# Gate and up weights kept as bare four-bit values, their scales put on the sums in PSUM, and the pair products' high parts moved to GpSimd

**Trace summary.** The page is one execution under the profiler, slowest core; times in us unless marked ns, Lnnn a source line. Parts: engine busy times, 40 slices in busy tenths (PEclk is TensorE's granted clock), DMA queues, the critical chain, the costliest instruction groups (busy, mean ns, idle before and its releaser), DMA issues.

```text
span 1099.5 us, 16452 instructions
## 1 busy us (share of the span) xinstructions
PE 997.6 (91%) x5864; PEld 589.5 (54%) x5864; DVE 804.4 (73%) x1339; ACT 352.1 (32%) x586; POOL 422.5 (38%) x487
## 2 busy tenths in 40 slices
PE   0244598999999999999999999999999999999997
PEld 0123477555555555455555555555555555555484
DVE  4999999688866897488856897488857897575121
ACT  2202343333323433234333333234323343312121
POOL 3514454335354444235344444334434444400100
PEclk9956799999999999999999999999999999999999
DMA  4513011020101111110001111110101110100000
GB/s 119 114 41 74 20 40 30 21 58 30 30 21 48 30 30 39 53 37 29 30 20 48 31 32 36 60 30 29 30 26 57 32 32 19 39 1 1 20 20 19
DMA packets 29449, 40.56 MB, mean 37 GB/s; under 512 B 4856, under 2 KB 16760, under 8 KB 29368
## 3 DMA queue, kind: packets, MB, share of 16 engines
q1 hardware_dynamic: 29368, 39.47, 13.1%
HBM read 30.92 MB, written 8.54 MB: 36 GB/s over the span
## 4 chain that ended last, share of the span: by engine, by line
PE 83%; DVE 11%; issue 3%; DMA 1%; SPq 1%; POOL 0%; ACT 0%; DVEq 0%; ACTq 0%; POOLq 0%
PE conv L511 19%; PE up L520 6%; PE up L521 6%; PE up L519 6%; PE gate L519 6%; PE gate L520 6%; PE gate L521 6%; PE up L559 3%; PE up L558 3%; PE gate L558 3%; PE gate L559 3%; PE up L557 3%; PE gate L557 3%; PE turn_b L463 2%; PE turn_a L463 2%
## 5 line engine op out<-in xcount | busy, mean ns | idle before, releaser
L511 PE MATMUL conv<-pair_hi,t_in 128*128 128x288 f16 x1280 | 239.2, 295 | 44.3 <-DVE z L817 36.0
L823 DVE TENSOR_REDUCE o_cols<-z 128x128 f32<-128x1152 f32 x128 | 275.9, 2156 | 4.4
L290 POOL TENSOR_TENSOR pair<-c_cols 128x1024 f32<-128x1024 f32 x64 | 144.0, 2249 | 239.0 <-ACT c_cols L606 239.0
L511 PEld LDWEIGHTS conv<-pair_hi,t_in 128*128 128x128 f16 x1280 | 126.7, 100 | 103.9 <-DVE z L817 41.9
L809 DVE TENSOR_TENSOR z<-conv,q_cols 128x512 f32<-128x512 f32 x128 | 88.0, 687 | 104.3 <-PE conv L511 98.6
L298 POOL TENSOR_TENSOR pair_lo<-pair,pair_hi 128x1152 f16<-128x1152 f32 x64 | 153.9, 2423 | 4.4 <-ACT pair_hi L622 4.4
L519 PE MATMUL up<-xn_cols,w_gu 128*128 128x512 f16 (+1 forms) x396 | 141.3, 357 | 0.0
L520 PE MATMUL up<-xn_cols,w_gu 128*128 128x512 f16 (+1 forms) x396 | 141.3, 357 | 0.0
L521 PE MATMUL up<-xn_cols,w_gu 128*128 128x512 f16 (+1 forms) x396 | 141.3, 357 | 0.0
L519 PE MATMUL gate<-xn_cols,w_gu 128*128 128x512 f16 (+1 forms) x396 | 140.7, 355 | 0.3 <-DVE x L870 0.3
L520 PE MATMUL gate<-xn_cols,w_gu 128*128 128x512 f16 (+1 forms) x396 | 140.7, 355 | 0.0
(11 more groups left out here) (118 smaller groups left out, 1400.4 us busy)
## 6 DMA issues: line engine op xcount, KB each, us to landing
c_in<-ctx SPq DMA_DIRECT2D x64, 128.0 KB
x_in<-x SPq DMA_DIRECT2D x64, 128.0 KB
t_in<-toeplitz_taps SPq DMA_DIRECT2D x32, 256.0 KB, 3.3
out<-x SPq DMA_DIRECT2D x64, 128.0 KB
h<-gu_rows SPq DMA_DIRECT2D x6, 384.0 KB, 8.8
h<-dn_rows SPq DMA_DIRECT2D x4, 320.0 KB, 5.7
x<-gu_packed SPq DMA_DIRECT2D x1, 704.0 KB, 4.2
h<-gu_rows SPq DMA_DIRECT2D x2, 256.0 KB, 12.3
```

The source lines that it names most:

```text
L290: eng.tensor_tensor(pair32[:, g, 0:4 * HALF].rearrange("p g (d c) -> p g d c", d=4), spread(first, 0, 4), spread(first, 8, 4), ALU.mult).t ...
L511: mm = pe.matmul(conv_bank[:, half, 0:PAIRS], w, m[:, q % 2, 2 * b + half, :], start=(b == 0 and part == 0 and m is pair_hi), stop=(b == n ...
L823: dve.tensor_reduce(o_cols[:, q % 2, n, :].rearrange("p (g c) -> p g c", g=2), terms.rearrange("p g (s c) -> p g c s", s=SLOTS_Z), AX_X, A ...
```

**Old kernel.**

| what | value |
|---|---|
| median of 3 runs | 1100.26 us (1100.02 to 1100.3) |
| the profiled execution | 1101.33 us, span 1099.5 us |
| TensorE (PE) busy | 997.6 us, 91% |
| VectorE (DVE) busy | 804.4 us, 73% |
| GpSimd (POOL) busy | 422.5 us, 38% |
| ScalarE (ACT) busy | 352.1 us, 32% |
| chain that ended last | PE 83%, DVE 11%, issue 3% |

**Computes.**

```python
x = x + tanh(g_xattn) * attn(ctx, ctx, layernorm(x), taps, D, 8)
x = x + tanh(g_ffn)   * ffn(layernorm(x), gate_up_packed, gate_up_scales, down_packed, down_scales)

def attn(k, v, q, taps, D, head_dim):        # 32 heads of 8 channels, L = 512
    kv  = einsum('bhil,bhjl->bijhl', k, v)   # k is v: 36 of the 64 pairs differ
    out = causal_convolution(kv, taps) + kv * D
    return einsum('bijhl,bhil->bjhl', out, q)

def ffn(x, ...):                             # weights: FP4 value * f16 scale, one scale per 128 inputs and output
    gate, up = split(x @ w_gu.T)             # 512 -> 2 * 1408
    y = (silu(gate) * up) @ w_down.T         # 1408 -> 512
    return y / rms(y)
```

**Modification.** The gate and up weights are unpacked to bare four-bit values, exact in one f16 part, so each block of 128 inputs needs two products (weights by high rows, weights by low rows) in place of three. The scales go on the running sum: after block k (k = 0, 1, 2) ScalarE multiplies the PSUM bank in place by s[k]/s[k+1], one value for each output, and the next block is added to it; the last scale goes into the SiLU and into the product with up. So that TensorE needn't stand still, four tiles are in flight, one at each block. The down products are spread over four PSUM banks and interleaved. GpSimd computes the pair products a second time, with f16 output, as the high parts. `z` holds its terms in adjacent couples (5 slots of 2, one of them zero, in place of 9 slots).

```diff
-            def products(bank, steps):
-                for k, (sta, mov) in enumerate(steps):
-                    pe.matmul(bank, sta(0), mov(0), start=(k == 0), stop=False)
-                    pe.matmul(bank, sta(0), mov(1), start=False, stop=False)
-                    mm = pe.matmul(bank, sta(1), mov(0), start=False, stop=(k == len(steps) - 1))
+def steps_of(block):
+    return [(block - k, k) for k in range(LB - 1, -1, -1) if 0 <= block - k < GU]
...
+            def gate_up_step(grp, tile, k):
...
+                if k > 0:
+                    pe.wait_ge(step_scaled, grp.n * PER_GROUP + SCALED[tile, k - 1])
...
+                w = w_gu[:, k, tile * P:(tile + 1) * P]
+                pe.matmul(bank, w, xn_cols[:, grp.parity, 0, k, grp.columns()], start=(k == 0), stop=False,
+                          skip_group_check=(k > 0))
+                mm = pe.matmul(bank, w, xn_cols[:, grp.parity, 1, k, grp.columns()], start=False, stop=True,
+                               skip_group_check=(k > 0))
...
+            def rescale(grp, tile, k):
...
+                act.wait_ge(step_done, grp.n * PER_GROUP + SCALED[tile, k])
+                bank = pair_bank[u % 2][up][:, grp.columns()]
+                act.activation(bank, bank, ACT.Copy,
+                               scale=step_scale[:, k, up * IC + u:up * IC + u + 1]).then_inc(step_scaled, 1)
...
-            def pairs_high(grp, q, n):
...
-                act.activation(pair_hi[:, q % 2, 4 * n:4 * n + 4, :], pair32[:, 4 * n:4 * n + 4, :],
-                               ACT.Copy).then_inc(pairs_hi, 1)
+        def pairs_high(eng, grp, q, n):
+            if n == 0:
+                wait(eng, conv_done, (grp.head(q) - 1) * LB)
+            g = slice(4 * n, 4 * n + 4)
+            first = c_cols[:, g, 0:HALF]
+            eng.tensor_tensor(pair_hi[:, q % 2, g, 0:4 * HALF].rearrange("p g (d c) -> p g d c", d=4),
+                              spread(first, 0, 4), spread(first, 8, 4), ALU.mult).then_inc(pairs_hi, 1)
+            eng.tensor_tensor(pair_hi[:, q % 2, g, 4 * HALF:PAIRS], c_cols[:, g, 0:32], c_cols[:, g, 32:64],
+                              ALU.mult).then_inc(pairs_hi, 1)
...
-SLOTS_Z = 9
+SLOTS_Z = 5
...
                 dve.tensor_reduce(o_cols[:, q % 2, n, :].rearrange("p (g c) -> p g c", g=2),
-                                  terms.rearrange("p g (s c) -> p g c s", s=SLOTS_Z), AX_X,
+                                  z[:, n % 2].rearrange("p g (s c) w -> p g c s w", s=SLOTS_Z), AX_XY,
                                   ALU.add).then_inc(o_ready, 1)
...
+DOWN_AT = {22: (0, 0), 23: (0, 1), 24: (1, 0), 25: (1, 1), 26: (0, 2), 27: (1, 2), 28: (2, 0), 29: (2, 1),
+           30: (2, 2), 31: (3, 0), 32: (3, 1), 33: (3, 2)}
...
-            sp.wait_ge(rows_stored, 32)
-            for batch in range(len(GATE_BATCHES)):
-                spread_gate_scales(batch)
...
-                dve.wait_ge(gu_spread[batch], 32)
-                for part in range(2):
...
-                    dve.tensor_tensor(w_gu[:, part, :, cols].rearrange("p (t k) o -> p t k o", t=TB), values, both,
-                                      ALU.mult).then_inc(w_scaled, 1)
+                dve.tensor_scalar(w_gu[:, :, cols], w_gu[:, :, cols], 2.0 ** 14, None, ALU.mult).then_inc(w_scaled, 1)
```

More of the change, by code:

```diff
@@ L58 @@
 DOWN_PARTS = (range(0, 4), range(4, 8), range(8, IC))
+DOWN_AT = {22: (0, 0), 23: (0, 1), 24: (1, 0), 25: (1, 1), 26: (0, 2), 27: (1, 2), 28: (2, 0), 29: (2, 1),
+           30: (2, 2), 31: (3, 0), 32: (3, 1), 33: (3, 2)}
+SQUARE_AT = {27: 0, 28: 1, 31: 2, 34: 3}
+FINISH_AT = {28: 0, 29: 1, 32: 2, 35: 3}
+def steps_of(block):
+    return [(block - k, k) for k in range(LB - 1, -1, -1) if 0 <= block - k < GU]
+BLOCKS = GU + LB - 1
+SCALED = {}
+for _m in range(BLOCKS):
+    for _step in steps_of(_m):
+        if _step[1] < LB - 1:
+            SCALED[_step] = len(SCALED) + 1
+PER_GROUP = len(SCALED)
 TB = 2
@@ L71 @@
     SLOTS[_b + 5] += [("stats", _q + 2)]
-    SLOTS[_b + 6] += [("conv", _q, 3)]
+    SLOTS[_b + 6] += [("conv", _q, 3), ("rows", _q + 2)]
     if _q:
         SLOTS[_b + 3] += [("turn_out", _q - 1)]
+        SLOTS[_b + 4] += [("norm", _q - 1)]
         SLOTS[_b + 6] += [("turn_x", _q - 1)]
 SLOTS[30] += [("turn_out", QUAD - 1)]
+SLOTS[31] += [("norm", QUAD - 1)]
 SLOTS[33] += [("turn_x", QUAD - 1)]
@@ L197, in flamingo_block @@
         k_small = sb("k_small", [HEADS, 8], F32)
-        scales = sb("scales", [P, (GU + IC) * LB], F16)
-        scale_parts = sb("scale_parts", [P, 4, (GU + IC) * LB], F32)
-        scale16 = sb("scale16", [P, 2, (GU + IC) * LB], F16)
+        gate_scales = sb("gate_scales", [P, LB, GU], F16)
+        gate_zeros = sb("gate_zeros", [P, LB, GU], F32)
+        gate_s = sb("gate_s", [P, LB, GU], F32)
+        step_scale = sb("step_scale", [P, LB, GU], F32)
+        scales = sb("scales", [P, IC * LB], F16)
+        scale_parts = sb("scale_parts", [P, 3, IC * LB], F32)
+        scale16 = sb("scale16", [P, 2, IC * LB], F16)
         kp = silu_g[0:HEADS].rearrange("p a s -> p (a s)")[:, 0:P + L]
@@ L250, in flamingo_block @@
             sem("bits_done"), sem("w_scaled"), sem("scales_split"), sem("rows_stored"))
-        gu_spread = [sem(f"gu_spread{n}") for n in range(len(GATE_BATCHES))]
+        step_ready, step_done, step_scaled = sem("step_ready"), sem("step_done"), sem("step_scaled")
         dn_spread = sem("dn_spread")
@@ L370, in store @@
                                  x1[64 * half:64 * half + 64, grp.parity, q, :]).then_inc(stored[grp.parity], 16)
[L372 to L382, removed]
             def spread_down_scales():
@@ L415, in one_group @@
                                 load_factor(grp.next())
-                    if u >= 26 and (u - 26) % 3 == 0 and (u - 26) // 3 < len(tiles):
-                        store(grp.prev(), tiles[(u - 26) // 3])
+                    if FINISH_AT.get(u, QUAD) < len(tiles):
+                        store(grp.prev(), tiles[FINISH_AT[u]])
             first = static_group(0)
[L420 to L423, removed]
             load_c(first, LEAD)
             load_x(first, LEAD)
+            sp.dma_start(gate_scales[:, :, :], gu_scales).then_inc(scales_in, 16)
+            sp.dma_start(scales[:, :], dn_scales).then_inc(scales_in, 16)
+            sp.dma_start(ident[:, :], identity).then_inc(ident_in, 16)
             sp.dma_start(const[:, TANH_X:TANH_X + 1], g_xattn.partition_broadcast(P)).then_inc(small_in, 16)
@@ L536, in gate_or_up @@
                     pe.wait_ge(silu_done, f + u - 1)
[L537 to L540, removed]
+                bank = pair_bank[u % 2][up][:, grp.columns()]
[4 more added lines that the diff above has]
+                               skip_group_check=(k > 0))
+                if k < LB - 1:
+                    mm.then_inc(step_done, 1)
+                elif up:
+                    mm.then_inc(up_done, 1)
+                else:
+                    mm.then_inc(gate_done, 1)
             def down(grp, s, part):
@@ L549, in down @@
                         pe.wait_ge(h_ready, f + IC - 1)
+                    elif place == 2:
+                        pe.wait_ge(h_ready, f + IC)
                     else:
-                        pe.wait_ge(out_ready, grp.head(s) - 1)
+                        pe.wait_ge(out_ready, grp.head(s) - 2)
                 for c in DOWN_PARTS[part]:
@@ L554, in down @@
                         pe.wait_ge(h_lo, f + c + 1)
-                    bank = y_bank[place % 2][:, :]
+                    bank = y_bank[place][:, :]
                     rows = slice(s * P, s * P + P)
@@ L576, in one_group @@
                             turn_x(grp, q)
[L577 to L580, removed]
+                    if tiles and 0 <= u < BLOCKS:
+                        for tile, k in steps_of(u):
+                            gate_up_step(grp.prev(), tile, k)
+                    if tiles and u in DOWN_AT and DOWN_AT[u][0] < len(tiles):
+                        place, part = DOWN_AT[u]
+                        down(grp.prev(), tiles[place], part)
             pe.wait_ge(ident_in, 16)
@@ L645, in silu @@
                 act.activation(silu_g[:, u % 2, grp.columns()], pair_bank[u % 2][0][:, grp.columns()], ACT.Silu,
-                               scale=col(GATE_S)).then_inc(silu_done, 1)
+                               scale=step_scale[:, LB - 1, u:u + 1]).then_inc(silu_done, 1)
+            def rescale(grp, tile, k):
+                u, up = tile // 2, tile % 2
+                if isinstance(grp.n, int) and grp.n == 0 and tile == 0 and k == 0:
+                    act.wait_ge(step_ready, 6)
+                act.wait_ge(step_done, grp.n * PER_GROUP + SCALED[tile, k])
+                bank = pair_bank[u % 2][up][:, grp.columns()]
+                act.activation(bank, bank, ACT.Copy,
+                               scale=step_scale[:, k, up * IC + u:up * IC + u + 1]).then_inc(step_scaled, 1)
             def h_high(grp, u):
@@ L662, in one_group @@
```

(79 more changed lines are left out.)

119 lines of the change are left out of this document (59 added, 60 removed).

**Forecast.** TensorE, busy 698.9 of 700 us, was taken to set the pace. 12 us saved a group gave 96 over eight groups' worth of rows, the start about 15 more, the last group some 10 back: about 1000 us, between 945 and 1055.

**Outcome.** Change in run time: +4.0%.

The changed kernel took 1144.82 us (median of 4 runs, 1140.4 to 1146.98) against 1100.14 us: the ratio is 1.0401, 95% interval 1.037 to 1.0432. It is slower, by 45 us, though TensorE has 792 matmuls less to do.

The account below looks back on a forecast made before the run.

Parts of the forecast that it names:

- TensorE would need 102 us a group, 18.7 less: Gate and up: removing 88 of 264 matmuls a group, 0.21 us each, saves 18.7 us; TensorE alone then needs 102.
- A third of the gain would be lost in the steps of gate and up, 109 us a group: In 25 gate and up steps TensorE waits for ScalarE after each block: 109 us a group, 12 saved.
- busy sums of engines: Work a group after the change: ScalarE about 72 us, GpSimd 74, VectorE 85, all with room in TensorE's 102 on average.
- The other side: Strongest rival: TensorE and ScalarE alternate, half of ScalarE's 72 us adds to 102: 138 a group, about 1230; slower overall 0.05.
- Rescaling 0.55 to 0.6 us, second products 2.25 us, VectorE's sum 1.7 us: Costs per operation: ScalarE's 66 rescalings a group, GpSimd's eight second pair products, VectorE's sum of ten terms in couples.
- The start, bound by VectorE, gets 15 us shorter: Start: half of eight 2.14 us scale multiplications and 7.4 us waiting for spread scales go, about 15 us in all.
- The last group, with ScalarE in its chain and no convolution beside it, takes 10 us more: End of the kernel: the last group gives back some 10 us of the saving.

**Why the prediction was wrong.**

It forecast 1000 us, 945 to 1055, and faster with a chance of 0.93; measured were 1144.8 us, slower by 4%.

**The main cause.** In this program each engine works through one queue, and an operation that waits keeps those behind it waiting (4.43 us in the timeline below). The change put two operations that wait for another engine ahead of work that TensorE needs at once. First, VectorE forms the low part of h in the same step in which ScalarE makes the high part; the kernel before gave ScalarE a step's lead. VectorE stood there for 171.6 us (19.7 before), with the weighing of the convolutions and the product that frees the up banks behind it. Second, ScalarE's normalisation waits for two scalars from GpSimd, 146.3 us in all (94.9 before), and now has three rescalings a step behind it that TensorE can't go on without. Putting the low part two steps later took the changed kernel from 1144.8 to 1091.7 us; putting the normalisation two steps later took it to 1100.9; both together to 1063.4, which is 3.5% faster than the kernel before. Of the 45 us lost, these two orders account for more than all: with them mended, the change is a gain. In a group (the four heads that repeat) TensorE stood idle for 0.2 us before, 18.5 in the changed kernel and 7.4 with both moves, which left its busy time at the changed kernel's 110 us.

One head of the changed kernel shows the second of the two. ScalarE's timeline (start, us, line; in brackets its idle time and what ended it):

```profile
512.42 0.67 ACT L677 ACTIVATE gate<-gate,step_scale 128x512 f32<-128x512 f32 x1
512.99 0.68 ACT L677 ACTIVATE up<-up,step_scale 128x512 f32<-128x512 f32 x1
513.56 0.69 ACT L677 ACTIVATE gate<-gate,step_scale 128x512 f32<-128x512 f32 x1
518.69 0.85 ACT L652 ACTIVATE xn_rows<-x,head_small 128x512 f32<-128x512 f32 x1 [4.43 <-POOL head_small L757]
519.44 0.67 ACT L667 ACTIVATE silu_g<-gate,step_scale 128x512 f32<-128x512 f32 x1
520.01 0.65 ACT L677 ACTIVATE up<-up,step_scale 128x512 f32<-128x512 f32 x1
```

and TensorE's at the same time:

```profile
515.83 0.38 PE L559 MATMUL up<-xn_cols,w_gu 128*128 128x512 f16 x1
...
517.81 0.38 PE L559 MATMUL up<-xn_cols,w_gu 128*128 128x512 f16 x1
520.72 0.39 PE L557 MATMUL up<-xn_cols,w_gu 128*128 128x512 f16 x1 [2.53 <-ACT up L677]
520.94 0.38 PE L559 MATMUL up<-xn_cols,w_gu 128*128 128x512 f16 x1
521.29 0.39 PE L557 MATMUL gate<-xn_cols,w_gu 128*128 128x512 f16 x1
521.52 0.42 PE L559 MATMUL gate<-xn_cols,w_gu 128*128 128x512 f16 x1
521.87 0.61 PE L557 MATMUL up<-xn_cols,w_gu 128*128 128x512 f16 x1
```

ScalarE does nothing for 4.43 us at the normalisation. The product that the next rescaling of an up bank works on had ended at 516.2 us (515.83 + 0.38), but that rescaling ran only at 520.01, and TensorE waited 2.53 us for it. Soon after, TensorE's matmuls come at longer intervals. The clock it was granted is the third number from the end:

```profile
515.00:520.00 5.00, 2.25 (x11) 0.74 (x9) 4.86 (x11) 1.31 (x2) 4.92 (x6) 1.00 0.00 0
520.00:525.00 5.00, 4.28 (x15) 1.72 (x16) 2.91 (x4) 4.24 (x8) 3.25 (x2) 0.67 0.00 0
...
522.00:523.00 1.00, 1.00 (x3) 0.30 (x2) 0.61 (x1) 0.97 (x3) 1.00 (x1) 0.50 0.00 0
```

TensorE was busy for 2.25 of the 5 us from 515 to 520; from 522 to 523 it was granted 0.50, the lower of its two levels (1.2 of 2.4 GHz).

**Point by point.**

- *TensorE would need 102 us a group, 18.7 less.* The products did go (792 matmuls fewer, PE busy 905.9 us in place of 997.6). With its clock at 1.00 (both moves and no rescalings) TensorE was busy for 105.0 us a group, 17.0 less than before; in the changed kernel, with a granted clock of 0.97, for 109.5. But that time was not TensorE's to give: with the rescalings left out and the order as the change has it, a group still took 124.2 us, against 122.2 before. With the order mended as well it took 113.3 us. Of the 11 us over 102 there, 3 are TensorE's own work and 8.3 idle time, nearly all of it in waits for VectorE (38 of 42 us in five groups); what holds VectorE there was not tried.
- *A third of the gain would be lost in the steps of gate and up, 109 us a group.* This is the step that failed. It compared busy sums of engines with the time at hand, and guessed the rest. The sums were right: over five groups ScalarE was busy for 72.1 us a group (72 forecast), GpSimd for 74.2 (74), VectorE for 89.6 (85). Measured were 128.0 us: all of the gain lost and 5.8 us more. ScalarE, VectorE and GpSimd all had room, 57%, 70% and 57% of the stretch from 200 to 900 us busy; the room was spent waiting, each engine at the head of its queue.
- *The other side: TensorE and ScalarE take turns, 138 us a group, 1230 us.* The direction was right and the loss about a third of that (5.8 us a group over the kernel before, where 138 is 16 over it), but the mechanism was only part of it. The rescalings cost 50 us (1144.8 to 1095.3 without them, a single execution); the order of two other operations cost 81. In the groups, once the order is mended, the rescalings cost TensorE no more idle time (7.4 us a group with them, 8.3 without) but a lower clock: 0.97 in place of 1.00, which is 5 us of busy time a group.
- *Rescaling 0.55 to 0.6 us, second products 2.25 us, VectorE's sum 1.7 us.* Sized about rightly: three rescalings in a row start 0.57 us apart (0.67 us each), the second product took 2.24 us, the sum 1.49 us for 1280 elements in couples, 2.16 for 1152 before.
- *The start, bound by VectorE, gets 15 us shorter.* It got 11 us longer. VectorE did lose its multiplications and waits there, but GpSimd's second products lengthen the chain of the first heads: made alone in the kernel before, that move cost 20 us, 18 of them in the start. With it undone in the changed kernel the first group was done at 212.7 us, 213.4 before, so even then next to nothing of the 15 us showed; with the move kept and the rescalings left out it was done at 217.0.
- *The last group, with ScalarE in its chain and no convolution beside it, takes 10 us more.* It took 46.1 us for 43.5, and the last full group, beside half the convolutions, 94.5 for 102.8. So the end got some 5 us shorter where 10 longer was forecast, a small term; leaving the rescalings out of the changed kernel made it 17 us shorter still, so ScalarE does stand in its chain.

Not tried by themselves: the down products over four banks, and the couples in `z`.

**What to carry to other kernels.**

When a change makes TensorE wait for an engine that it did not wait for before, list what stands in that engine's queue ahead of the new work, and what each of those operations waits for in turn; a busy share of 57% says nothing about that. Give an operation that waits for another engine a step or two of slack in the queue before giving it less work: here two reorderings of a few lines each were worth 81 us, and without them the removed third of the products brought no gain. A time per repeated group, taken from the same instruction five groups apart, separates a loss in the start from one in the steady part at once; over the same groups, busy and idle time of TensorE tell a wait from a lower clock.

**What the runs showed of the hardware.**

VectorE's low part of h reads two tensors in SBUF. In the changed kernel one of 512 columns took at most 0.69 us, or 1.37 us and more (mean 1.64, 0.96 before). VectorE's timeline:

```profile
547.23 1.38 DVE L899 TENSOR_TENSOR h<-h 128x512 f16<-128x512 f32 x1 [2.47 <-ACT h L683]
...
558.95 0.69 DVE L899 TENSOR_TENSOR h<-h 128x512 f16<-128x512 f32 x1 [5.10 <-ACT h L683]
...
566.38 2.40 DVE L899 TENSOR_TENSOR h<-h 128x512 f16<-128x512 f32 x1
```

and GpSimd's around it:

```profile
545.69 5.16 POOL L337 TENSOR_TENSOR pair_lo<-pair,pair_hi 128x1152 f16<-128x1152 f32 x2
...
565.99 2.23 POOL L318 TENSOR_TENSOR pair<-c_cols 128x1024 f32<-128x1024 f32 x1 [10.83 <-ACT c_cols L636]
```

The slow ones began while GpSimd was inside an instruction, and the last ended 0.56 us after that instruction (566.38 + 2.40 against 565.99 + 2.23); the one at 558.95, with GpSimd idle, took 0.69 us. The whole run says the same: 55 of its 99 low parts began inside a GpSimd instruction of over 0.3 us, and every one ended 0.55 us after that instruction (0.28 us the six of 256 columns); the other 44 took at most 0.69 us. The Trainium skill, page "SBUF — State Buffer", section "Who interferes with whom", says that a VectorE instruction with two SBUF inputs contends with a GpSimd instruction that reads SBUF, and that this contention is an exclusive lock. The trace agrees, with these numbers. With both moves the operation took 0.78 us on average, and 1.32 with the rescalings left out as well, so these waits may be part of what the moves gave and of what is left; they were not tried by themselves. Taking GpSimd's second products away brought it to 1.33 us without a faster group, so they don't explain the loss.

VectorE's sum over `z` took 2157 ns before, with nine terms 256 bytes apart, and 1486 ns after, with ten in couples of neighbours. The Trainium skill, page "SBUF — State Buffer", section "Door 1: The DMA port swizzle (why `[64,N]` ≈ `[32,N]`)", says that accesses need at least two hits in a 16-byte line for full bandwidth. The two sums agree with that; no other layout was tried.
